# A recommendation tower on one core: the orders of three engines rewritten, and one table's one-hot moved from ScalarE to VectorE

**Profiler page.** How to read it: one execution, slowest core, us unless ns; L and a number is a source line. 1 busy time by engine, 2 the same in 40 slices (tenths; PEclk the granted TensorE clock), 3 DMA queues, 4 the chain that set the end, 5 groups by cost and what they waited for, 6 DMA issues and landing times.

```text
span 121.3 us, 1913 instructions
## 1 busy us (share of the span) xinstructions
PE 103.2 (85%) x685; PEld 88.4 (73%) x685; DVE 54.4 (45%) x121; ACT 65.0 (54%) x115; POOL 72.6 (60%) x79
## 2 busy tenths in 40 slices
PE   0656999999999999779998869698997869994993
PEld 0213787786888888588998758598896659993890
DVE  0799688799899970013335202032510202351120
ACT  5499749999999885326354431424533142341111
POOL 2787777780677777776777777677777700005000
PEclk9999999999999999999999999999999999999999
DMA  2894996346289511121222223121232200002000
GB/s 46 261 265 95 273 252 203 138 118 199 84 271 364 121 34 55 43 73 43 65 62 85 70 83 88 51 65 43 62 87 69 68 22 0 0 5 59 6 0 1
DMA packets 7266, 11.91 MB, mean 98 GB/s; under 512 B 3389, under 2 KB 4343, under 8 KB 7258
## 3 DMA queue, kind: packets, MB, share of 16 engines
q1 hardware_dynamic: 4909, 7.17, 20.4%
q0 software_dynamic: 2272, 4.57, 13.8%
q10 hardware_dynamic: 77, 0.07, 0.2%
HBM read 11.01 MB, written 0.00 MB: 91 GB/s over the span
## 4 chain that ended last, share of the span: by engine, by line
POOL 41%; PE 29%; issue 15%; DVE 5%; DMA 4%; ACTq 3%; ACT 2%; SPq 0%
POOL feat L312 41%; PE psX L353 7%; PE psX L354 7%; PE psG L393 6%; PE psL L421 3%; ACTq L249 3%; DMA feat<-in_tbl,idx 2%; DVE onehot_v L586 2%; DVE featT L618 2%; DMA ids_rows<-in_ids_t 2%; PE psL L435 2%; PE psG L368 1%; PE psL L411 1%; PE psL L334 1%; ACT hi L485 1%
## 5 line engine op out<-in xcount | busy, mean ns | idle before, releaser
L312 POOL DMA_INDIRECT feat<-in_tbl,idx x68 | 70.2, 1032 | 25.5 <-issue 20.1
L393 PE MATMUL psG<-featT 128*123 128x108 f32 x256 | 28.7, 271 | 1.3 <-ACT featT L479 1.3
L393 PEld LDWEIGHTS psG<-featT 128*123 128x123 f32 x256 | 28.1, 188 | 1.6 <-ACT featT L479 1.5
L586 DVE TENSOR_SCALAR onehot_v<-ids_rel 125x512 fp32r<-125x512 f32 x63 | 25.1, 437 | 3.6 <-PE psX L354 3.2
L353 PE MATMUL psX<-onehot_v,hi 125*128 125x512 f32 x63 | 25.7, 407 | 0.0
L354 PE MATMUL psX<-onehot_v,lo 125*128 125x512 f32 x63 | 25.5, 405 | 0.0
L592 DVE COPY z<-psG 27x216 f32<-27x216 f32 x32 | 12.2, 382 | 29.2 <-PE psG L393 28.7
L479 ACT ACTIVATE featT<-psX 128x512 f32<-128x512 f32 (+1 forms) x21 | 17.5, 841 | 12.6 <-PE psX L368 6.7
L516 ACT ACTIVATE z<-psG 27x216 f32<-27x216 f32 x32 | 10.9, 340 | 18.8 <-PE psG L393 18.5
L353 PEld LDWEIGHTS psX<-onehot_v,hi 125*128 125x128 f32 x63 | 12.5, 199 | 2.8
L354 PEld LDWEIGHTS psX<-onehot_v,lo 125*128 125x128 f32 x63 | 12.5, 199 | 2.8
(11 more groups left out here) (35 smaller groups left out, 84.9 us busy)
## 6 DMA issues: line engine op xcount, KB each, us to landing
whole<-in_tbl SPq DMA_DIRECT2D x9, 448.0 KB
feat<-in_tbl,idx POOLq DMA_INDIRECT x68, 2.5
w1z<-in_w_pairs SPq DMA_DIRECT2D x1, 768.0 KB
w<-in_W SPq DMA_DIRECT2D x1, 512.0 KB
whole<-in_tbl SPq DMA_DIRECT2D x9, 52.0 KB
bottomT<-in_bottom_t SPq DMA_DIRECT2D x1, 256.0 KB, 4.5
w1b<-in_w_bottom SPq DMA_DIRECT2D x1, 256.0 KB
zT<-z SPq DMA_DIRECT2D x3, 39.0 KB
```

Source lines behind the costliest of these rows:

```text
L312: nc.gpsimd.indirect_dma_start(feat[:, k % FU, i, :], None, tables[f - 1], bass.IndirectOffsetOnAxis(idx[:, t, f - 1:f], 0)).then_inc(rows ...
L393: done = nc.tensor.matmul(psG[n % 2][0:FS * (GS - 1) + F, g // GB, (g % GB) * GS * F:(g % GB + 1) * GS * F], later, four[:, :, 0:F], start ...
L586: nc.vector.tensor_scalar(onehot_v[:, k % RV, :], ids_rel[0:Q, q % RI], float(r), None, ALU.is_equal).then_inc(onehot_v_made, 1)
```

**Timings so far.**

- median of 3 runs: 123.42 us (123.08 to 124.4)
- profiled execution, its own time: 123.17 us
- profiled execution, span of the trace: 121.3 us
- TensorE matmul busy: 103.2 us (85%)
- ScalarE busy: 65.0 us (54%)
- VectorE busy: 54.4 us (45%)
- GpSimd busy: 72.6 us (60%)
- chain that ended last, by engine: GpSimd 41%, TensorE 29%, issue 15%

**Task.**

```python
e = jnp.stack([tbl_0[ids[:, 0]], ..., tbl_25[ids[:, 25]]], axis=1)        # 512 x 26 x 128
all_emb = jnp.concatenate([bottom[:, None, :], e], axis=1)                # 512 x 27 x 128
gram = jnp.einsum('bfd,bgd->bfg', all_emb, all_emb)
z = gram[:, TRIU_I, TRIU_J]                                               # 512 x 351
h = jnp.concatenate([z, bottom], axis=1)
h = jnp.maximum(h @ W_top1 + b_top1, 0.0)                                 # 479 -> 512
h = jnp.maximum(h @ W_top2 + b_top2, 0.0)                                 # 512 -> 256
y = h @ W_top3                                                            # 256 -> 1
```

**Patch.** ScalarE makes no one-hot of table 0 any more, so VectorE makes eight of that table's one-hots instead of seven. The lists of TensorE, ScalarE and VectorE are in another order. TensorE spreads the sixth id row behind the first lookup, transposes t1 behind s2 instead of s1, and t5, t6, t7 later among the lookups; the transposes alternate with the Gram groups one by one; in the last part t19 comes ahead of a7 instead of a9, and b2, b3, c1 and a8 to a11 come behind g15.

```diff
-    CHUNKS_A = [1, 1, 1, 1, 1, 1, 1, 1, 1]
+    CHUNKS_A = [0, 1, 1, 1, 1, 1, 1, 1, 1]
...
-    PE_PLAN = steps("""i0 i1 i2 i3 i4 i5 s0 t0 s1 i6 i7 t1 s2 s3 i8 t2 s4 t3 t4 s5 s6 t5 s7 t6 s8 t7 g0 g1 t8 t9 g2 g3 g4
-        t10 g5 g6 t11 g7 a0 t12 a1 a2 a3 b0 t13 t14 b1 g8 g9 t15 g10 g11 c0 a4 t16 a5 a6 a7 t17 b2 b3 c1 a8
-        t18 t19 a9 a10 g12 g13 g14 g15 a11 b4 b5 c2 a12 a13 a14 a15 b6 b7 c3""")
-    ACT_PLAN = steps("""i0 i1 o1 i2 h0 i3 h1 o1 h2 o1 i4 e0 y0 h3 i5 k0 e1 y1 h4 o2 e2 i6 i7 h5 e3 y2 h6 o2 e4 i8 y3 y4 h7
-        e5 h8 o1 e6 y5 o1 e7 y6 e8 y7 z0 z1 y8 y9 z2 z3 z4 y10 z5 z6 y11 z7 a0 y12 a1 b0 y13 y14 z8 z9 y15
-        z10 z11 c0 y16 a2 a3 y17 b1 a4 y18 y19 a5 z12 z13 z14 z15 p b2 c2 a6 a7 b3""")
-    DVE_PLAN = steps("""o10 l0 o1 l1 o4 l2 o9 l3 o6 l4 o10 l5 o4 l6 o10 l7 o3 l8 o6 z0 z1 z2 z3 z4 z5 z6 z7 a0 a1 b0 z8 z9
-        z10 z11 a2 a3 b1 c1 a4 z12 z13 z14 z15 a5 b2 a6 a7 b3 c3""")
+    PE_PLAN = steps("""i0 i1 i2 i3 i4 s0 i5 t0 s1 i6 s2 i7 t1 s3 i8 t2 s4 t3 s5 t4 s6 s7 t5 s8 t6 t7 g0 t8 g1 t9 g2 t10 g3
+        g4 t11 g5 g6 t12 g7 a0 t13 a1 t14 a2 g8 g9 t15 a3 g10 t16 g11 b0 b1 t17 c0 a4 a5 t18 a6 t19 a7 g12
+        g13 g14 g15 b2 b3 c1 a8 a9 a10 a11 b4 b5 c2 a12 a13 a14 a15 b6 b7 c3""")
+    ACT_PLAN = steps("""i0 i1 i2 h0 o1 h1 i3 h2 o2 e0 i4 y0 h3 i5 e1 h4 k0 o1 e2 i6 h5 y1 o1 i7 e3 y2 h6 i8 o1 e4 y3 h7 o1
+        e5 y4 h8 o1 e6 e7 y5 e8 y6 y7 z0 y8 z1 y9 z2 y10 z3 z4 y11 z5 z6 y12 z7 a0 y13 y14 a1 z8 z9 y15 z10
+        y16 z11 b0 y17 c0 a2 y18 y19 a3 z12 z13 z14 z15 p b1 a4 a5 b2 c2 a6 a7 b3""")
+    DVE_PLAN = steps("""o7 l0 o3 l1 o1 l2 o14 l3 o3 l4 o6 l5 o11 l6 o8 l7 o6 l8 o5 z0 z1 z2 z3 z4 z5 z6 z7 a0 z8 z9 a1 z10
+        z11 b0 a2 a3 z12 z13 z14 z15 b1 c1 a4 a5 b2 a6 a7 b3 c3""")
```

**Estimate beforehand.** Bound by GpSimd's gather loop until the last table row is fetched, then by a serial TensorE tail with ScalarE's pack between. Sum: -0.8 - 0.9 + 6.5 = +4.8, less about 0.4: +4.4 us, so 127.8 us, range 126.3 to 129.4.

**Outcome.** Run time went up by 5.3%.

| | before | after |
|---|---|---|
| median of all runs | 123.35 us (10 runs, 122.79 to 128.05) | 130.52 us (10 runs, 129.26 to 137.65) |
| ratio, 95% interval | | 1.0529 (1.0479 to 1.0578) |
| profiled execution, time / span | 123.17 / 121.3 us | 128.68 / 126.9 us |
| mean granted clock of TensorE | 1.0 | 0.987 |
| GpSimd busy | 72.6 us | 75.2 us |

The change made the kernel 5.3% slower, about 6.5 us by the ratio (0.0529 x 123.35). The ratio is formed from the faster executions of each kernel alone and the medians from all of them, so the two differ. The profiled execution accounts for 5.5 us.

What follows compares the result with a forecast made beforehand.

Steps and rivals of the forecast that it cites:

- the main cause: Tail behind the last grams: tile 2's layers follow c1 serially on TensorE before tile 3, 6.5 us more.
- the landed input: Tail, at a12: its input will have landed by then, which takes about 0.4 us off the loss.
- Ahead of the grams: Behind the last transpose t19: one layer-1 block instead of two before the last grams, 0.9 us less.
- The step that failed: Early stage: lookups start about 1.0 us earlier, GpSimd's wait for t2 shrinks, the last unit lands 0.8 us earlier.
- earlier tables would win back the whole wait and cancel the tail: Early-stage rival: the 3.78 us wait and about 1.5 us of gather lengthening go, about 123.4 us; given little chance.
- TensorE would lose speed while it waits for c1: Tail rival: an idle TensorE before c1 may lose its speed, adding 1 to 2 us; no chance of its own given.

**Why the prediction was wrong.**

The direction and the main cause were right; the loss was put at 4.4 us and is 6.5 us by the ratio, so that the time lies above the range.

**Main cause, as forecast.** The loss is made behind the last Gram groups. The whole of tile 2's layers (four blocks of layer 1, two of layer 2, and layer 3, c2) stands there in TensorE's order, one after the other, ahead of tile 3. They start behind c1 (layer 3 of tile 1), which waits until ScalarE has issued three packing DMAs and made its half of layer 2. The prediction put the serial work at 6.5 us, less 0.4 because tile 3's input would have landed by then, so 6.1; the traces show 6.20 (11.31 us instead of 5.11 from the grams' end to the first block of tile 3). That 6.1 came so near has luck in it, since two errors cancel: the serial work was 0.3 us less than forecast, and the landed input saved only 0.12 (tile 3's four blocks took 3.77 instead of 3.89). With the new orders only from tile 0's layer 1 on (the new tail on the old head) the kernel took 1.038 (1.030 to 1.046) of the time before; with the old orders from there on, and the new ones ahead (the new head and middle), 1.0006 (0.995 to 1.006). With the packing DMAs taken off ScalarE, c1 and the end came 2.1 us earlier; but the wait behind them is no part of the 6.20 us, since it is there in the kernel before too (4.51 us from the grams' end to the step behind the pack, in both).

**Ahead of the grams, as forecast.** With one layer-1 block instead of two behind the last transpose, 0.9 us were to be saved. From the last gather's issue to the first gram it was 3.88 us (100.30 - 96.42) instead of 4.67 (100.87 - 96.20), so 0.79 less. The chain no longer runs through that gather: the last transpose (t19) now stands behind a block of layer 1, so the gather before the last (issued at 95.17 us) led to the grams.

**The step that failed: that the head start of the lookups reaches the last gather.** The prediction had the first lookup 1.0 us earlier, took 0.2 off for one spread of ids, and concluded: "that wait shrinks by about 0.8 us", GpSimd's wait of 3.78 us for the third transposed unit (t2), and the gathers behind it run at their own pace, so that the last unit lands 0.8 us earlier. The last gather was issued 0.22 us later, an error of 1.0 us. Two things were left out.

First, the early start of the lookups did not reach the third transposed unit: 1.13 us at the first lookup, 0.12 us at the transpose. It was no accident of one execution: in the five traces with the new lookups this transpose came at 30.02 to 30.99 us and the last gather was issued at 96.40 to 97.16; in the two with the old lookups and t2 in its old place, it came at 29.89 and 30.14 us, and the gather at 95.96 and 96.20. The prediction charged 0.2 us for a spread of ids that moves behind the first lookup. But the change also parts two spreads that stood side by side: between the first lookup and the transpose there are now four single spreads of 0.42 to 0.43 us, 1.69 in all, where there were a pair of 0.65 and one of 0.43, 1.08 in all. A lookup's first matmul took 0.43 instead of 0.24 us where it follows a spread directly. Together this is 0.8 of the 1.0 us lost on the way.

Second, the gathers took longer than before. The one ahead of the wait was issued at 28.13 us instead of 25.75, and the wait, 3.78 us before, became 1.34 with nearly the same end. Since a wait was left, this cost nothing in this execution; but behind the wait the gathers took 0.34 us longer too, which made 0.22 us late of 0.12 early. That tables loaded earlier lengthen the gathers is likely but not shown: in the four other traces with the new lookups that gather was issued at 26.99 to 30.39 us, with the same early orders. Of a still earlier transpose only about 1.0 us could have been used, since that gather and its gap ended at 29.90. And the wait is not worth its length even when it is taken away: with the third transpose put ahead of two lookups in the kernel before, the 3.78 us went, a wait of 2.51 for the fourth came in its place, and the time fell by 0.8% (0.3 to 1.3). So each transpose in turn is held by the lookups ahead of it on TensorE. With the new lookups alone the kernel took 1.006 (1.002 to 1.011) of the time before.

So in the profiled execution the sum is 6.20 - 0.79 + 0.22 = 5.63 us, which is the difference of the spans (126.9 - 121.3). The 4.4 us of the prediction miss it by 1.2: 1.0 for the failed step, and 0.2 for the sizes of the rest.

**What stays open.** The ratio asks for 6.5 us, the profiled execution shows 5.5. Where the other 1 us lies was not seen: it is in executions that have no trace. Five of the eight executions behind the ratio have a lower mean granted clock (0.96 to 0.973) than the profiled one (0.987), but two others at 0.987 take over 130 us, so the mean clock does not settle it. It does not tell where in an execution the clock fell: a fall among the first Gram groups cost the profiled one nothing, and one behind c1 cost another kernel 1.5 us (below). A fall behind c1 in the executions without a trace could be the missing 1 us; that is not shown. Also the two halves do not quite add up: 1.038 for the tail and 1.0006 for the rest against 1.053 for both.

**The rivals.** That earlier tables would win back the whole wait and cancel the tail was not borne out: the new head and middle without the new tail are at 1.0006. That TensorE would lose speed while it waits for c1, and add 1 to 2 us, was not seen in the profiled execution: after 2.42 us of idle time it went on at a granted clock of 1.00. It was seen with the new tail on the old head, in an execution of 129.77 us: after the same 2.42 us the granted clock was 0.66 in the mean of 110 to 115 us, and from c1 to the first block of tile 3 it took 1.49 us more. So this rival is open for the executions without a trace.

**What to carry to other kernels.**

When an order is rewritten, count what of the in-order engine's work stands behind the last input: work that could have filled the waits for earlier inputs becomes serial there, at its full length. Look also at what the small step that releases it stands behind in the other engine's list; here three DMA issues on ScalarE held it by 2.1 us in the changed kernel. A wait for one step of a chain is at most an upper bound of what moving that step can give (here a wait of 3.78 us gave about 1 us): look at the next step of the same chain, which may wait next.

**What the runs showed of the hardware.**

Not expected: TensorE's clock fell in the middle of the changed kernel, and in the profiled execution this cost the end nothing. It had idled 2.08 us for gathered rows; these are the stretches just after (stretch, its length, busy time of PE, PEld, DVE, ACT and POOL, granted clock, DMA share, GB/s):

```profile
58.00:62.00 4.00, 1.92 (x18) 1.77 (x18) 1.22 (x4) 1.45 (x5) 3.08 (x4) 1.00 0.20 59
62.00:66.00 4.00, 4.00 (x24) 4.00 (x23) 0.76 (x2) 1.42 (x3) 3.09 (x4) 0.57 0.22 59
66.00:70.00 4.00, 4.00 (x40) 4.00 (x40) 1.30 (x4) 1.96 (x5) 3.00 (x4) 1.00 0.28 80
```

TensorE's timeline of the same stretch:

```profile
61.56 0.63 PE L368 MATMUL psX<-ident,feat 128*128 128x128 f32 x4 [2.08 <-DMA feat<-in_tbl,idx]
62.02 5.23 PE L393 MATMUL psG<-featT 128*123 128x108 f32 x32
...
67.53 3.59 PE L393 MATMUL psG<-featT 128*123 128x108 f32 x32
```

A mean of 0.57 means that TensorE ran at 1.2 GHz for most of the stretch and at 2.4 GHz for the rest; the same 32 Gram matmuls took 5.23 us instead of 3.59. The 1.64 us vanish in later waits for gathers, which GpSimd issued every 1.25 us all along. The wait for ScalarE in the tail (2.42 us) was followed by no fall here, and by one in the trace of the new tail on the old head, where it was just as long; the length of a wait alone did not decide it. The Trainium skill ("TensorE: Matmul & The Clock Gate", HAM oscillation) tells of a kernel whose TensorE is set back to the slow clock by waits for DMAs and begins the next burst slowly; the trace agrees for the wait for gathered rows, with the 5.23 us above. The wait in the tail was not for a DMA but for ScalarE.
